# Rearranging the small operations of a group norm, and the place of a constant write, in an eight-core attention kernel

**Trace summary.** How to read it: one execution, slowest core, us unless ns; L and a number is a source line. 1 busy time by engine, 2 the same in 40 slices (tenths; PEclk the granted TensorE clock), 3 DMA queues, 4 the chain that set the end, 5 groups by cost and what they waited for, 6 DMA issues and landing times.

```text
span 414.3 us, 6293 instructions; the slowest of 8 cores (411.1 to 414.3 us)
## 1 busy us (share of the span) xinstructions
PE 391.8 (95%) x2469; PEld 220.5 (53%) x2469; DVE 295.1 (71%) x345; ACT 199.0 (48%) x364; POOL 176.4 (43%) x82
## 2 busy tenths in 40 slices
PE   8799989969999999999998998999999999999996
PEld 4665567724576555555334553477554554433454
DVE  4423466863488888978797774369888988797974
ACT  2210244204238446877575622326652967576750
POOL 1710013210007580996746521001954499491760
PEclk9889999999999999999999999999999999999999
DMA  5920000006990000000000000996000000000002
GB/s 125 259 88 2 0 2 0 2 0 146 232 229 4 1 2 2 0 0 2 0 2 0 2 2 0 234 227 148 2 2 0 2 0 2 0 0 2 2 27 76
DMA packets 11164, 18.90 MB, mean 46 GB/s; under 512 B 1280, under 2 KB 3456, under 8 KB 11136
## 3 DMA queue, kind: packets, MB, share of 16 engines
q1 hardware_dynamic: 10704, 18.29, 18.5%
q10 hardware_dynamic: 432, 0.21, 0.2%
HBM read 4.87 MB, written 1.05 MB: 14 GB/s over the span
## 4 chain that ended last, share of the span: by engine, by line
PE 75%; DVE 15%; POOL 4%; ACT 3%; issue 2%; DVEq 0%; ACTq 0%; POOLq 0%
PE psum L923 18%; PE psum L1083 17%; PE psum L1112 14%; PE psum L1129 10%; DVE acc_dve L552 9%; PE psum L1143 5%; POOL acc_pool L552 3%; PE psum L1126 3%; PE psum L1094 2%; PE psum L1078 2%; DVE stats L767 1%; PE psum L932 1%; ACT prob L734 1%; PE psum L959 1%; DVE side L794 1%
## 5 line engine op out<-in xcount | busy, mean ns | idle before, releaser
L879 DVE TENSOR_REDUCE negmax<-psum 128x1 f32<-128x1024 f32 x136 | 161.2, 1218 | 35.1 <-PE psum L1083 34.9
L734 ACT ACTIVATE prob<-psum 128x512 f32<-128x512 f32 x272 | 146.2, 600 | 67.6 <-PE psum L1112 57.2
L552 POOL TENSOR_TENSOR acc_pool<-prob 128x1024 f32<-128x1024 f32 (+2 forms) x16 | 40.8, 2551 | 175.1 <-ACT prob L734 112.4
L1112 PE MATMUL psum<-Q,K 100*128 100x256 f32 (+1 forms) x416 | 104.2, 344 | 6.0 <-ACT prob L734 3.9
L552 POOL TENSOR_TENSOR acc_pool<-acc_pool,prob 128x1024 f32<-128x1024 f32 (+2 forms) x34 | 103.8, 3054 | 4.9
L1112 PEld LDWEIGHTS psum<-Q,K 100*128 100x128 f32 x416 | 65.7, 188 | 63.9 <-issue 45.4
L1083 PE MATMUL psum<-K,Q 96*128 96x512 f32 x272 | 92.7, 425 | 0.0
L1129 PE MATMUL psum<-prob,vT 128*32 128x256 f32 (+1 forms) x768 | 74.8, 461 | 0.0
L1083 PEld LDWEIGHTS psum<-K,Q 96*128 96x128 f32 x272 | 45.0, 189 | 21.7 <-issue 11.1
L552 DVE TENSOR_TENSOR acc_dve<-acc_dve,prob 128x256 f32<-128x256 f32 (+2 forms) x28 | 42.2, 1507 | 3.0 <-ACT prob L734 0.3
L1129 PEld LDWEIGHTS psum<-prob,vT 128*32 128x32 f32 x768 | 16.8, 108 | 23.7 <-issue 14.4
(11 more groups left out here) (132 smaller groups left out, 299.1 us busy)
## 6 DMA issues: line engine op xcount, KB each, us to landing
K<-hi SPq DMA_DIRECT2D x12, 256.0 KB, 5.2
Q<-wqk_sb SPq DMA_DIRECT2D x12, 256.0 KB, 9.0
K<-lo SPq DMA_DIRECT2D x6, 256.0 KB, 5.7
Q<-products SPq DMA_DIRECT2D x6, 256.0 KB, 8.5
K<-products SPq DMA_DIRECT2D x6, 256.0 KB, 11.3
image<-in_x SPq DMA_DIRECT2D x4, 256.0 KB, 5.4
Q<-hi SPq DMA_DIRECT2D x4, 256.0 KB, 9.7
wqkv_sb<-in_wqkv2T SPq DMA_DIRECT2D x1, 768.0 KB, 7.2
```

The source lines that it names most:

```text
L552: engine.tensor_tensor(total, so_far, this, ALU.add).then_inc(summed[by], 1)
L734: act.activation(slot_of(layer, g, s)[:, at:at + width], bank(e)[:, 0:width], ACT.Exp, scale=1.0 if layer == 1 else SCALE).then_inc(taken( ...
L879: dve.tensor_reduce(negmax[group_number(e) % len(negmax)][:, at:at + 1], psum[:, two:two + 2, :].rearrange("p a n -> p (a n)"), AX_X, ALU. ...
L1112: ins = pe.matmul(bank(e)[:, a * w:(a + 1) * w], K[0:ROWS, h, kt * P:(kt + 1) * P], Q[0:ROWS, h, q0:q0 + w], start=True, stop=True)
```

**Starting point.**

- median time of 3: 421.15 us (lowest 419.98)
- profiled execution: time, span of its slowest core: 416.06 us, 414.3 us (core 7)
- spans of the eight cores: 413.5, 411.9, 413.5, 411.1, 413.9, 413.6, 414.0, 414.3 us
- mean granted clock of TensorE, cores 0 to 7: 0.995, 0.995, 0.996, 1.000, 0.996, 0.996, 0.996, 0.991
- granted clock of core 7 from 14.4 to 18.5, 18.5 to 24.3, 24.3 to 26.9 us: 0.89, 0.50, 0.98
- TensorE, VectorE, ScalarE, GpSimd busy: 95%, 71%, 48%, 43%
- chain of waits: TensorE, VectorE, GpSimd, ScalarE: 75%, 15%, 4%, 3%

**Reference program.**

```python
def group_norm(x, scale, bias):                 # blocks 0 (32 groups), 2 and 3 (8 groups)
    mean = xr.mean(axis=(2, 3, 4)); var = xr.var(axis=(2, 3, 4))
    return (xr - mean) * rsqrt(var + 1e-5) * scale + bias
# block 0
attn = softmax(einsum('bhcn,bhdn->bhcd', q, k) * dh ** -0.5)
x = x + proj(einsum('bhcd,bhdn->bhcn', attn, v))
# block 1: one head of 32 channels, 1024 x 1024 scores, no norm
# blocks 2, 3: 8 heads of 32 channels
attn = softmax(einsum('bncd,bncf->bndf', q, k) * hd ** -0.5)
x = x + proj(einsum('bndf,bncf->bncd', attn, v))     # block 3 adds to the normed x
```

**Patch.** The plan writes K's selector rows after the second bias product of layer 0 (`("projb", 1)`) instead of before the first output product, and GpSimd waits for that product's VectorE step in place of layer 0's `gb`. In each norm, VectorE now forms mean squared plus epsilon per tile and the negated mean. TensorE averages the three columns and adds the averages of the squares with a second matmul into the same bank; VectorE forms the variance and the negated mean times the scale; GpSimd does the power alone; VectorE forms `ga` and `gb`. The counts of matmuls on the constant tile change.

```diff
-WARM = {"norm": 2, "apply": 13, "softmax": 11, "stacks": 16}
-FILL = {("turn", 0): 12, ("rows",): 1}
+WARM = {"norm": 6, "apply": 11, "softmax": 10, "stacks": 16}
+FILL = {("turn", 0): 12, ("mix", 0): 1}
...
-             ("attv", 0), ("attv", 1), ("attb",), ("mix", 0), ("mix", 1), ("projb", 0), ("setup",),
-             ("out0", 0, 0), ("projb", 1), ("out0", 1, 0), ("add0", 0, 0), ("add0", 1, 0),
+             ("attv", 0), ("attv", 1), ("attb",), ("mix", 0), ("mix", 1), ("projb", 0),
+             ("out0", 0, 0), ("projb", 1), ("setup",), ("out0", 1, 0), ("add0", 0, 0), ("add0", 1, 0),
...
 # GpSimd
                 if e[0] == "power":
-                    pool.wait_ge(*taken(("mean", layer)))
-                    own(pool.tensor_tensor(rstd[:, :], gvar[:, :], half_power[:, :], ALU.pow))
-                    own(pool.tensor_tensor(ga[:, :], rstd[:, :], col(f"gn{layer}_scale"), ALU.mult))
-                    own(pool.tensor_tensor(shift[:, :], gm[:, :, 0], ga[:, :], ALU.mult))
-                    pool.tensor_tensor(gb[:, :], col(f"gn{layer}_bias"), shift[:, :], ALU.subtract).then_inc(affine_ready, 1)
+                    pool.wait_ge(gvar_ready, T * NORMS[("norm", layer)])
+                    pool.tensor_tensor(rstd[:, :], gvar[:, :], half_power[:, :], ALU.pow).then_inc(rstd_ready, 1)
                 elif e[0] == "setup":
-                    pool.wait_ge(affine_ready, 1)
+                    pool.wait_ge(*taken(("projb", 1)))
...
 # VectorE, norm
-                        ins = dve.bn_aggr(mv[:, t, :], stats[:, t, :, :].rearrange("p a s -> p (a s)"))
-                    own(ins)
-
-                    own(dve.tensor_tensor(small[:, :], mv[:, :, 0], mv[:, :, 0], ALU.mult))
-                    dve.tensor_tensor(mv[:, :, 1], mv[:, :, 1], small[:, :], ALU.add).then_inc(moments_ready, 1)
+                        ins = dve.bn_aggr(mv[:, t, 0:2], stats[:, t, :, :].rearrange("p a s -> p (a s)"))
+                    ins.then_inc(moments_ready, 1)
+                    dve.wait_ge(moments_ready, done - T - 1)
+                    for t in range(T):
+                        dve.tensor_scalar(small[:, t:t + 1], mv[:, t, 0:1], mv[:, t, 0:1], EPS, ALU.mult, ALU.add
+                                          ).then_inc(moments_ready, 1)
+                    dve.tensor_scalar(mv[:, :, 2], mv[:, :, 0], -1.0, None, ALU.mult).then_inc(moments_ready, 1)
 # VectorE, mean
-                    own(dve.tensor_copy(gm[:, :, :], moments))
-                    own(dve.tensor_tensor(small[:, :], moments[:, :, 0], gm[:, :, 0], ALU.mult))
-                    dve.scalar_tensor_tensor(gvar[:, :], moments[:, :, 1], EPS, small[:, :], ALU.add,
-                                             ALU.subtract).then_inc(taken(e)[0], 1)
-                elif e == ("power", 0):
-
-                    dve.wait_ge(set_up, N_SET_UP)
-                    dve.wait_ge(pool_step, 2)
+                    moments = bank(e)[:, 0:3 * T].rearrange("p (t s) -> p t s", t=T)
+                    for t in range(T):
+                        dve.tensor_scalar(gvar[:, t:t + 1], moments[:, t, 0:1], moments[:, t, 2:3], moments[:, t, 1:2],
+                                          ALU.mult, ALU.add).then_inc(gvar_ready, 1)
+                    dve.tensor_tensor(shift[:, :], moments[:, :, 2], col(f"gn{e[1]}_scale"), ALU.mult).then_inc(taken(e)[0], 1)
+                elif what == "power":
+
+                    dve.wait_ge(const_loaded, 32)
+                    layer, done = e[1], (1 + T) * NORMS[("norm", e[1])]
+                    dve.wait_ge(*taken(("mean", layer)))
+                    dve.wait_ge(rstd_ready, NORMS[("norm", layer)])
+                    dve.tensor_tensor(ga[:, :], rstd[:, :], col(f"gn{layer}_scale"), ALU.mult).then_inc(affine_ready, 1)
+                    for t in range(T):
+                        dve.scalar_tensor_tensor(gb[:, t:t + 1], shift[:, t:t + 1], rstd[:, t:t + 1], col(f"gn{layer}_bias", t),
+                                                 ALU.mult, ALU.add).then_inc(affine_ready, 1)
+                    if layer:
+                        continue
+                    dve.wait_ge(affine_ready, done - T)
                     dve.tensor_scalar(ga_n[:, :], ga[:, :], 1.0 / N, None, ALU.mult).then_inc(gains_ready, 1)
                     own(dve.tensor_tensor(side[0][:, :, 0], mv[:, :, 0], ga[:, :], ALU.mult))
...
 # TensorE, mean
-                    pe.matmul(bank(e)[:, 0:2 * T], const_sb[:, mean:mean + P], mv[:, :, :].rearrange("p t s -> p (t s)"),
-                              start=True, stop=True).then_inc(filled(e)[0], 1)
+                    group_mean = const_sb[:, mean:mean + P]
+                    pe.wait_ge(moments_ready, (2 + T) * NORMS[("norm", e[1])])
+                    pe.matmul(bank(e)[:, 0:3 * T], group_mean, mv[:, :, :].rearrange("p t s -> p (t s)"), start=True, stop=True)
+                    pe.matmul(bank(e)[:, 1:3 * T:3], group_mean, small[:, :], start=False, stop=True,
+                              skip_group_check=True).then_inc(filled(e)[0], 1)
```

More of the change, by code:

```diff
@@ L379, in build @@
     STACKED = [Count(PLAN, lambda e, s=s: e[0] == "stack" and home(*e[2:]) == s, lambda e: 16 * 3) for s in range(SPLIT_BUFFERS)]
-    DVE_STEPS = Count(PLAN, lambda e: e[0] in ("norm", "mean", "softmax0", "invert") or e in (("power", 0), ("projb", 0)),
-                      lambda e: {"norm": 2, "mean": 2, "power": 1, "projb": 1, "softmax0": 4, "invert": 1}[e[0]])
-    POOL_STEPS = Count(PLAN, lambda e: e[0] == "power", lambda e: 3)
+    DVE_STEPS = Count(PLAN, lambda e: e[0] in ("softmax0", "invert") or e in (("power", 0), ("projb", 0)),
+                      lambda e: {"power": 1, "projb": 1, "softmax0": 4, "invert": 1}[e[0]])
     SUMS = {by: Count(PLAN, lambda e, by=by: e[0] == "sum" and SUMMERS[e[1]][e[2]][e[3]] == by) for by in ("pool", "dve")}
@@ L425, in build @@
         stats = sb("stats", [P, T, NSTAT, 6])
-        mv = sb("mv", [P, T, 2])
-        gm = sb("gm", [P, T, 2])
+        mv = sb("mv", [P, T, 3])
         gvar, rstd, ga, gb, small, shift, ga_n = (sb(name, [P, T]) for name in
@@ L467, in build @@
         set_up, max_rows_cleared, selectors = sem("set_up"), sem("max_rows_cleared"), sem("selectors")
-        dve_step, pool_step = sem("dve_step"), sem("pool_step")
+        dve_step, gvar_ready, rstd_ready = sem("dve_step"), sem("gvar_ready"), sem("rstd_ready")
         stats_ready, moments_ready, affine_ready = (sem(k) for k in (
@@ L653, in _ @@
                     _, layer, t, i = e
-                    act.wait_ge(affine_ready, NORMS[("norm", layer)])
+                    act.wait_ge(affine_ready, (1 + T) * NORMS[("norm", layer)])
                     act.activation(normed[:, t, chunk(i)], image[:, t, chunk(i)], ACT.Identity,
@@ L769, in _ @@
                     dve.wait_ge(stats_ready, STATS.before(e))
+                    done = (2 + T) * NORMS[e]
                     for t in range(T):
-                        ins = dve.bn_aggr(mv[:, t, :], stats[:, t, :, :].rearrange("p a s -> p (a s)"))
-                    own(ins)
-                    own(dve.tensor_tensor(small[:, :], mv[:, :, 0], mv[:, :, 0], ALU.mult))
-                    dve.tensor_tensor(mv[:, :, 1], mv[:, :, 1], small[:, :], ALU.add).then_inc(moments_ready, 1)
+                        ins = dve.bn_aggr(mv[:, t, 0:2], stats[:, t, :, :].rearrange("p a s -> p (a s)"))
[5 more added lines that the diff above has]
+                    dve.tensor_scalar(mv[:, :, 2], mv[:, :, 0], -1.0, None, ALU.mult).then_inc(moments_ready, 1)
                 elif what == "mean":
@@ L779, in _ @@
                         dve.wait_ge(const_loaded, 32)
-                    moments = bank(e)[:, 0:2 * T].rearrange("p (t s) -> p t s", t=T)
-                    own(dve.tensor_copy(gm[:, :, :], moments))
-                    own(dve.tensor_tensor(small[:, :], moments[:, :, 0], gm[:, :, 0], ALU.mult))
-                    dve.scalar_tensor_tensor(gvar[:, :], moments[:, :, 1], EPS, small[:, :], ALU.add,
-                                             ALU.subtract).then_inc(taken(e)[0], 1)
-                elif e == ("power", 0):
-                    dve.wait_ge(set_up, N_SET_UP)
-                    dve.wait_ge(pool_step, 2)
+                    moments = bank(e)[:, 0:3 * T].rearrange("p (t s) -> p t s", t=T)
[15 more added lines that the diff above has]
+                    dve.wait_ge(affine_ready, done - T)
                     dve.tensor_scalar(ga_n[:, :], ga[:, :], 1.0 / N, None, ALU.mult).then_inc(gains_ready, 1)
@@ L792, in _ @@
                     dve.tensor_copy(gram01, bank(("grams", 0))[:, P:C]).then_inc(gram01_ready, 1)
-                    dve.wait_ge(affine_ready, 1)
+                    dve.wait_ge(affine_ready, done)
                     dve.tensor_copy(side[0][:, :, 1], gb[:, :])
@@ L812, in _ @@
                     _, layer, t, i = e
-                    dve.wait_ge(affine_ready, NORMS[("norm", layer)])
+                    dve.wait_ge(affine_ready, (1 + T) * NORMS[("norm", layer)])
```

(1 more changed line is left out.)

**Predicted.** TensorE was taken to carry 75% of the chain of waits, so time it loses there reaches the end. The terms 3.1 + 1.6 + 1.4 = 6.1 us led from 421.15 to 415.0 us, range 411.5 to 418.5.

**Outcome.** Run time went down by 1.1%.

The changed kernel took 415.41 us (median of 6, 415.17 to 415.61) where the kernel before took 420.61 us on the same occasion (median of 6). One of these six is an outlier of 2,047.61 us; without it they lie between 419.62 and 422.39 us with a median of 420.06 us, 4.7 us above the changed kernel. The ratio, 0.9894 (95% interval 0.9877 to 0.9910), leaves the outlier out too and counts the profiled execution of the kernel before, 416.06 us, so it makes the gain 4.5 us. Executions in which cores of a die stood at a mean granted clock of 0.81 to 0.93, with a time 4% or more longer, are left out of the ratios and of all that follows.

A forecast was written before the change was run, and what follows sets the result against it.

The forecast's parts named there:

- The wait: End of layer 0's norm: without VectorE's copy waiting behind GpSimd's cast, TensorE's small matmuls start 3.1 us earlier.
- The strongest way to no gain: Layer 0: later casts hold up its adds, 3.6 us each, and the clock falls there, giving about 422 us.
- The clock of layer 0: Small matmuls and eight products in layer 0 keep their granted clock: up to 2.2 us, counted as 1.6 us.
- The two later norms: Layers 2 and 3: square to first apply falls from 3.1 to 2.4 us, 0.7 us a norm, 1.4 in both.
- the fillers: Matmuls on the constant tile before the mean in layers 2 and 3: they end ahead of it; no size given.

**Why the prediction met the time, and where two of its terms were wrong.**

**The main cause.** The gain comes from writing K's selector rows later, which takes away a wait of VectorE behind GpSimd in layer 0, together with a clock that no longer falls. With that move alone in the kernel before, the time went from 416.5 to about 412.5 us. With the move and four more matmuls on the constant tile in front of each norm's mean it went to 411.1 us, and the whole change took 411.2 us beside it. The whole change without the move gave 0.9993 of the time of before (0.9978 to 1.0009).

**The wait (counted 3.1 us): right.** The prediction said that a short VectorE copy in layer 0 waits for GpSimd's first cast into K's selector rows, and TensorE for the copy. This copy of 128x2 elements fell from 3.54 to 0.16 us once no cast ran on GpSimd; with the casts back at their old place it took 3.30 us. TensorE's wait is read between the cross transpose (the first line) and the small matmuls behind it, here before the change, on a core with full clock:

```profile
14.58 0.27 PE L965 MATMUL psum<-const_sb,att 128*128 128x128 f32 x1
...
17.98 0.65 PE L974 MATMUL psum<-wqk_sb,side 128*32 128x64 f32 x32 [2.71 <-DVE side L796]
```

That is 3.40 us before, on every core, and 0.43 us after (15.32 to 15.75 on core 2): 3.0 us. With the move alone it was 0.62 us, so 2.8 us come from the move; the other 0.2 us come with the rest of the change, which takes away a filler at this place. The Trainium skill ("SBUF — State Buffer", "Who interferes with whom") says that VectorE copies can enter a mode that takes the ports it shares with GpSimd, and that whoever comes first holds them for the whole instruction; the trace agrees, since the copy ended with the first of the two casts.

**The strongest way to no gain, later casts that hold up the adds of layer 0: did not happen.** The pairs of adds beside the casts took 1.41 us, as before. By the same section a VectorE operation with at most one SBUF input, outside those modes, doesn't contend with GpSimd. These adds read PSUM and one SBUF tile, beside a column of offsets, and the trace agrees.

**The clock of layer 0 (counted 1.6 us): right in kind, too small.** It had been sized from cores at a mean clock of 0.996. The time is that of the slowest core, and the slowest core of the kernel before was nearly always one that had lost most clock. Over 18 further executions on two chips, cores at a mean clock of 1.00 spanned 411.7 us on average and cores at 0.991 or 0.992 spanned 414.5, and in 16 of the 18 the slowest core was of the latter kind. After the change, in four executions with the clock at 1.00 everywhere, the cores span 408.5 on average and the slowest 409.3. So 3.2 us is what a core with full clock gains (411.7 to 408.5), and the slowest core gains 5.2 (414.5 to 409.3): about 2.0 us for the clock.

**The two later norms (counted 0.7 us each, 1.4 in all): the step that failed.** The prediction took the squared-mean steps, a copy and two GpSimd steps out at full price, and put "two further short VectorE issues" and a matmul of 0.15 us in. It made the stretch from the square of the mean to the first apply 2.4 us instead of 3.1. Measured, that stretch is 3.03 us instead of 3.08, to 0.02 us the same on every core; from the aggregation before it, 3.44 against 3.50 us, a norm is 0.06 us shorter. The square of the mean had been counted as gone, and the new norm still forms it; ahead of the power VectorE issues five operations in either form. The single-column operations come in pairs that take 0.33, 0.34 and 0.48 us where one operation on both columns takes 0.16, and the second matmul starts 0.21 us behind the first. The move with fillers and the old norms was as fast as the whole change (411.1 and 411.2 us).

**What was missed: after the move, the fillers decide over the clock.** The prediction only asked whether they end ahead of the mean. With the move and the old norms, two fillers in front of the mean instead of six cost 1.4 us (412.5 against 411.1). In the changed kernel with all its old filler counts the time was 414.8 us, against 411.2 for the change as it is: 3.6 us. (Each pair was taken on two chips, on which the kernel before took 416.5 and 416.4 us.) The clock fell to 0.50 in layer 2's norm on seven of the eight cores with the old norms, and with the new norms in layer 2's on six and in layer 3's on all eight. With six fillers it stood at 1.00 in both norms on every profiled core, in the old norms and in the new. The kernel before, with the same two fillers, had kept 1.00 there in every core of its profile. TensorE's busy time ahead of the norm was the same with the clock kept and lost (in the three windows of 2 us ahead of the squares 1.44, 1.22 and 0.79 us before the move, 1.43, 1.21 and 0.79 us on a core that lost it after). What it is in the earlier start that makes two fillers too few is open.

**The sum.** Predicted 3.1 + 1.6 + 1.4 = 6.1 us. Measured were 4.7 us where the result was taken (420.06 to 415.41, without the outlier) and 5.2 us on another occasion (416.4 to 411.2). The 5.2 us are made of 3.2 us for a core at full clock, norms and fewer softmax fillers included, and 2.0 us of clock. That the absolute time came out within 0.4 us is luck: the sum started from 421.15 us, 1.1 us above 420.06, and took 1.4 us too much off, and the two errors cancel.

**What stays open.** In all six executions of the result the changed kernel had mean clocks of 0.986 and 0.994 on the two dies, with stretches at 0.81 behind both later norms in the profiled one; on another occasion it had 1.00 on every core. Which chip took the result is not on record. The profiled execution of the kernel before had none, but its timed ones that stand beside the result took 419.6 to 422.4 us, 3 us and more above 416.5, and their clocks are not on record. That both kernels ran under the same limit there is likely, and not shown. The Trainium skill ("TensorE: Matmul & The Clock Gate", "Seeing it yourself") tells of a peak-current limiter that takes a whole die to 13/16 of the clock. The 0.81 and the four cores that fell together agree with it. By that page a kernel with sustained dense matmuls on all cores is to be budgeted at that clock. The changed kernel keeps TensorE busy for over 90% of its span on all eight cores, and four executions had a mean clock of 1.00; for them the measurement decides.

**What to carry to other kernels.**

Write constants with GpSimd where VectorE has no copies between SBUF tiles to make: a copy of two columns waited 3.5 us behind a 3.6 us cast, and the idle TensorE behind it lost its clock too. Taking the stall away gained 4 us at once and 5 us with enough fillers. When a stall is taken away, look again at the fillers further on, since counts that held the clock before may no longer do. And when small column operations are regrouped, count issues and hand-overs, not only the longest operations: here a split in two single-column ones cost nearly all that the shorter chain gained.

**What the hardware did that had not been expected.**

- The clock fell to 0.50 in a norm that had kept 1.00 in the kernel before, after only a stall 65 us earlier had been removed: after the move, with two fillers, TensorE was busy for 0.79 of 2 us there and lost its clock, with six for 1.62 of 2 us and kept it. In the kernel before it had been busy for the same 0.79 of 2 us and had kept it.
- The granted clock took a value between its two levels, 0.81, for 15 us on all cores of one die and 7 us on those of the other, in a kernel that had a mean clock of 1.00 on all cores on another occasion.
- VectorE operations on a single column that take their scalars from tiles cost more than plain ones on two columns: pairs took 0.33 us from SBUF and 0.48 us with operands from PSUM (0.21 and 0.28 us each, partly overlapped), one operation on two columns 0.15 to 0.16. Whether the column count or the scalars make the difference was not tried.
